# Projecting, adding and storing each group inside the recurrence in place of after it

## The chip, the cores and the metric

The kernel runs on one core of a Trainium2 chip. The metric is the device time of one execution in microseconds (us). A profile of one execution gives the trace. TensorE (PE, its weight loads PEld) does the matrix products, VectorE (DVE) and ScalarE (ACT) the elementwise work, GpSimd (POOL) writes the descriptors of the indirect gathers, and SyncE (SP) issues the plain loads and stores. Engines meet through semaphores.

## The reference

A graph layer over 6250 nodes with 128 features. Each node has 32 neighbours, and an LSTM runs over them in order. Its last hidden state is projected and added to the node's own features.

```
h = relu(layernorm(x))
seq = h[col].reshape(6250, 32, 128)
for t in range(32):
    i, f, g, o = split(seq[:, t] @ w_ih.T + hid @ w_hh.T + b_ih + b_hh)
    c = sigmoid(f) * c + sigmoid(i) * tanh(g)
    hid = sigmoid(o) * tanh(c)
out = x + hid @ w_lin.T + b_lin
```

## The kernel before

The nodes lie in 13 groups: twelve of 512 nodes (four tiles of 128) and a tail of 106 (group 12, `BIG`). First a table with the input part of the gates of every node, `gate_table` (2 KB a row), is written to DRAM. Then each step of the recurrence gathers one row of it for each node.

The recurrence runs in two halves, objects of the class `Batch`. `first_half` holds groups 0 to 5, `second_half` groups 6, 7, 8, the tail, 9, 10 and 11 in this order; the first half does all its 32 steps before the second begins. One group in one step is a unit. The body of a half's loop is two steps long, so k runs over 12 or 14 units, and the last step of a half is k from `width` on in its last pass. The first pass and the last are written out, those between are a loop (`passes`).

Each engine has its own program, in the order of the units:

- GpSimd (L376, the tail L363) issues four indirect gathers for each unit, of 128 rows each, into one of six slots of `rows`. It waits until the slot's last rows have been used (`rows_used`) and, at each step's first unit, for the indices of the step (`idx_loaded`).
- TensorE (`gate_sums`) transposes the rows into four PSUM banks, one for each gate (L500), and adds the recurrent part (L513 to L515, the tail L509). Units alternate between PSUM banks 0 to 3 and 4 to 7. Order in a unit: the rows of the candidate and the forget gate, their recurrent parts, the rows of the input and the output gate (ahead of these last, `output_bank_free` waits until the unit two before has left the output bank), their recurrent parts. In the first step there is no recurrent part, and a unit is only twelve transposes.
- ScalarE does the sigmoids (L617) and tanhs (L625, L653).
- VectorE does, for each unit, the input part (L816), `new_cell` (L829) and `new_h` (L843), then the forget part of the next unit (L823) and, but in the last step, the low half of h (L848). In the last step `new_h` writes h into `cell`.
- SP loads the indices of a step (`load_steps`, L308), each when the rows of an earlier step have been used.

After both halves come the projections of all 13 groups. TensorE takes one group after the other, with eight matmul instructions for a full group, into PSUM bank g % 8 (L568), after waits for nearly the last `new_h`. VectorE adds each from PSUM to `x_sb`, which holds x + b_lin (L878), and SP stores each (L318, the tail L321) as 256 KB in rows of 512 bytes. SP then waits for all stores.

Of the kernel before, what the change touches and what calls it, by code (L numbers as in the profile page):

```python
# [32 lines left out]
class Batch:  # L33
# [7 lines left out]
    def __init__(self, groups, tail_group, n_steps, before):  # L41
        self.groups, self.tail_group, self.before = groups, tail_group, before
        self.width = len(groups)
        self.full_width = sum(g != tail_group for g in groups)
        self.body = 2 * self.width
        self.passes = n_steps // 2
        past = [(b.width, b.full_width) for b in before]
        self.unit0 = n_steps * sum(w for w, _ in past)
        self.full0 = n_steps * sum(f for _, f in past)
        self.recurrent0 = (n_steps - 1) * sum(w for w, _ in past)  # L50
        self.split0 = (n_steps - 1) * sum(f for _, f in past)

    def group(self, k):
        return self.groups[k % self.width]
# [29 lines left out]
def lstm_gnn(nc, x, steps, w_ih_t, w_hh_t, b_ih, b_hh, w_lin_t, b_lin, out):  # L84
# [31 lines left out]
    with ExitStack() as ctx:  # L116
# [123 lines left out]
        def is_split(b, i, k):  # L240

            return not (b.is_tail(k) or b.last_step(i, k))

        def two_before(b, i, k):

            if k >= 2:
                return b, i, k - 2
            if not (isinstance(i, int) and i == 0):
                return b, i - 1, b.body + k - 2
            return (batches[0], batches[0].passes - 1, batches[0].body + k - 2) if b is batches[1] else None  # L250
# [22 lines left out]
        def _(sp):  # L273
# [24 lines left out]
            def load_steps(b, i):  # L298
                for s in range(2):
                    if isinstance(i, int) and i == 0 and s == 0 and not b.before:  # L300
                        continue


                    wait_from_one(sp, rows_used, b.fulls(i, b.width * s) - b.full_width)
                    if b.tail_group in b.groups:
                        wait_from_one(sp, tail_used, 2 * i + s - 1)
                    t = 2 * i + s
                    sp.dma_start(step_idx[:, s, :], steps[bass.ds(t, 1), :, :].rearrange("a p n -> p (a n)")  # L308
                                 ).then_inc(idx_loaded[s], 16)

            passes(sp, load_steps)


            for g in range(GROUPS):
                sp.wait_ge(out_ready, g + 1)
                n0, t0 = g * W, g * TPG
                if g < BIG:
                    sp.dma_start(out[n0:n0 + W, :].rearrange("(n p) d -> p n d", p=P), x_sb[:, t0:t0 + TPG, :]  # L318
                                 ).then_inc(out_stored, 16)
                else:  # L320
                    sp.dma_start(out[n0:n_nodes, :], x_sb[0:tail, full_tiles, :]).then_inc(out_stored, 16)  # L321
            sp.wait_ge(out_stored, 16 * GROUPS)

        @block.gpsimd
# [60 lines left out]
        def _(pe):  # L385
# [79 lines left out]
            def cell_banks_free(b, i, k):  # L465
# [6 lines left out]
                else:  # L472
                    pe.wait_ge(cell_ready, past[0].recurrents(*past[1:]) + 1)

            def output_bank_free(b, i, k):

                past = two_before(b, i, k)
                if past is None:
                    return
                if is_split(*past):  # L480
                    pe.wait_ge(h_lo_ready, past[0].splits(*past[1:]) + 1)
# [3 lines left out]
            def gate_sums(b, i):  # L485
                for k in range(b.body):
                    if not b.before and b.first_step(i, k):
                        continue
                    g, s = b.group(k), k // b.width
                    is_tail, first_step = b.is_tail(k), b.first_step(i, k)  # L490
                    base, n = 4 * (k % 2), width(g)
                    unit = b.units(i, k)
                    slot = b.fulls(0, k) % SLOTS
# [62 lines left out]
            passes(pe, gate_sums)  # L556


            for g in range(GROUPS):

                pe.wait_ge(h_computed, n_units - 1 if g < 4 else n_units)
                b = first_half if g < half else second_half
                pe.wait_ge(h_computed, b.units(b.passes - 1, b.width + b.groups.index(g)) + 1)

                wait_from_one(pe, out_ready, g - 7)
                for j in range(TPG if g < BIG else 1):
                    m = P if g < BIG else tail
                    last = nc.tensor.matmul(ps[0:m, g % 8, j * dim:(j + 1) * dim], cell[:, g, j * P:j * P + m],  # L568
                                            w_lin_sb[:, :], start=(j == 0), stop=True, skip_group_check=True)
                last.then_inc(projected, 1)  # L570

        @block.scalar
        def _(act):
# [104 lines left out]
        def _(dve):  # L678
# [166 lines left out]
            def low_h(b, i, k):  # L845
# [2 lines left out]
                nc.vector.tensor_tensor(h_lo[:, g, :], ps[:, 4 * (k % 2) + OUTPUT, :], h_hi[:, g, :].bitcast(F32),  # L848
                                        ALU.subtract).then_inc(h_lo_ready, 1)

            def updates(b, i):
                first_pass = isinstance(i, int) and i == 0 and not b.before
                for k in range(b.body):
# [2 lines left out]
                    input_part_of(b, i, k)  # L856
                    if not b.first_step(i, k):
                        new_cell(b, i, k)
                    new_h(b, i, k)
                    following = next_unit(b, i, k)  # L860
                    if following and not following[0].first_step(*following[1:]):
# [6 lines left out]
                    add_b_lin(BIG)  # L868

            passes(dve, updates)  # L870


            dve.wait_ge(residual_ready, GROUPS)
            for g in range(GROUPS):
                dve.wait_ge(projected, g + 1)
                tiles = slice(g * TPG, g * TPG + TPG) if g < BIG else slice(full_tiles, n_tiles)
                m, c = (P, TPG) if g < BIG else (tail, 1)
                nc.vector.tensor_tensor(x_sb[0:m, tiles, :],  # L878
                                        ps[0:m, g % 8, 0:c * dim].rearrange("p (a d) -> p a d", a=c),
                                        x_sb[0:m, tiles, :], ALU.add).then_inc(out_ready, 1)  # L880


_OUT = ((6250, 128), "float32")
# [38 lines left out]
```

## Time and profile before

| | us |
|---|---|
| median of 3 runs | 2056.0 (2055.19 to 2057.07) |
| the profiled execution | 2056.6 |
| its span, first to last instruction | 2054.3 |
| mean granted TensorE clock | 0.989 of full |
| busy: PE, ACT, POOL, DVE | 93%, 71%, 74%, 67% of the span |

Busy shares are means over the set-up, the recurrence and the end, which have different limits. The time of the profiled execution stands beside the median, so a sum made on its span can be carried over.

### The profile page before, as it was taken

The numbers are of one execution on the slowest core, as the hardware profiler recorded it, in microseconds if no ns is written. First come the engines' busy times: TensorE is split into PE (matmuls) and PEld (weight loads), VectorE is DVE, ScalarE is ACT, GpSimd is POOL, SyncE is SP. The second block draws the span as 40 slices with busy tenths as digits, with TensorE's granted clock in tenths as the row PEclk, the third lists the DMA queues.
The fourth block names the chain that finished last, engine by engine and source line by source line (L and its number), as shares of the span: only waits on it lengthen the run. The fifth ranks groups of instructions, "written<-read, shape, count | busy, mean of one in ns | idle before, by whom it ended". The sixth has DMA issues, their size and how long they took to land.

```text
span 2054.3 us, 34463 instructions
## 1 busy us (share of the span) xinstructions
PE 1904.2 (93%) x11178; PEld 1540.9 (75%) x11178; DVE 1369.8 (67%) x2292; ACT 1456.1 (71%) x2547; POOL 1517.1 (74%) x1598
## 2 busy tenths in 40 slices
PE   8899999999999999999879999999999999999998
PEld 3478777777777777777667778777778777777777
DVE  8777666666666666666556666666666666666665
ACT  4667777777777777777667777777777777777764
POOL 4677777777777777777777777777777777777773
PEclk9999999999999999999989999999999999999999
DMA  7566767767766766667677776767777776676775
GB/s 262 195 207 211 211 210 211 210 211 211 210 211 210 212 209 211 211 210 212 203 213 205 208 203 201 210 204 207 204 202 209 203 204 206 204 207 204 200 211 169
DMA packets 165546, 426.88 MB, mean 208 GB/s; under 512 B 47497, under 2 KB 60126, under 8 KB 165514
## 3 DMA queue, kind: packets, MB, share of 16 engines
q0 software_dynamic: 136064, 405.08, 66.5%
q1 hardware_dynamic: 29300, 21.14, 3.3%
q8 instruction: 16, 0.26, 0.0%
q10 hardware_dynamic: 150, 0.27, 0.0%
q14 instruction: 16, 0.13, 0.0%
HBM read 410.28 MB, written 16.00 MB: 208 GB/s over the span
## 4 chain that ended last, share of the span: by engine, by line
POOL 58%; issue 20%; PE 12%; DMA 5%; DVE 4%; POOLq 1%; ACT 1%; SPq 0%; DVEq 0%; ACTq 0%
POOL rows L376 55%; PE ps L500 5%; DMA rows<-gate_table,step_idx 4%; POOL tail_rows L363 2%; PE ps L515 2%; PE ps L514 2%; PE ps L513 2%; DVE rows L731 1%; PE ps L568 1%; POOLq L373 0%; DVE h_lo L848 0%; DVE x_sb L787 0%; DVE moments L692 0%; DVE stats L685 0%; ACT cell L625 0%
## 5 line engine op out<-in xcount | busy, mean ns | idle before, releaser
L376 POOL DMA_INDIRECT rows<-gate_table,step_idx x1512 | 1432.4, 947 | 464.3 <-issue 448.7
L500 PEld LDWEIGHTS ps<-ident,rows 128*128 128x128 f32 x6024 | 689.9, 142 | 278.0 <-issue 151.7
L500 PE MATMUL ps<-ident,rows 128*128 128x128 f32 x6024 | 805.8, 277 | 98.9 <-DMA rows<-gate_table,step_idx 89.2
L617 ACT ACTIVATE ps<-ps,bias_cols 128x512 f32<-128x512 f32 (+1 forms) x1235 | 776.7, 634 | 122.5 <-PE ps L515 107.2
L513 PE MATMUL ps<-h_hi,w_hh_hi 128*128 128x512 f32 x1488 | 649.8, 437 | 0.0
L515 PE MATMUL ps<-h_hi,w_hh_lo 128*128 128x512 f32 x1488 | 589.6, 396 | 0.0
L514 PE MATMUL ps<-h_lo,w_hh_hi 128*128 128x512 f32 x1488 | 588.1, 395 | 0.0
L653 ACT ACTIVATE tanh_c<-cell 128x512 f32<-128x512 f32 x416 | 252.1, 606 | 392.6 <-DVE cell L829 384.4
L843 DVE TENSOR_TENSOR ps<-ps,tanh_c 128x512 f32<-128x512 f32 x372 | 260.3, 700 | 281.9 <-ACT tanh_c L653 281.9
L823 DVE TENSOR_TENSOR ps<-ps,cell 128x106 f32<-128x106 f32 (+1 forms) x403 | 268.5, 666 | 208.8 <-ACT ps L617 208.7
L515 PEld LDWEIGHTS ps<-h_hi,w_hh_lo 128*128 128x128 f32 x1488 | 280.4, 188 | 65.1
L816 DVE TENSOR_TENSOR input_part<-ps,cell 128x106 f32<-128x106 f32 (+1 forms) x403 | 264.1, 655 | 80.9 <-ACT ps L617 78.6
L513 PEld LDWEIGHTS ps<-h_hi,w_hh_hi 128*128 128x128 f32 x1488 | 283.0, 190 | 33.0
L514 PEld LDWEIGHTS ps<-h_lo,w_hh_hi 128*128 128x128 f32 x1488 | 283.7, 191 | 31.6
L829 DVE TENSOR_TENSOR cell<-ps,input_part 128x106 f32<-128x106 f32 (+1 forms) x403 | 265.7, 659 | 41.9
L625 ACT ACTIVATE cell<-ps,bias_cols 128x512 f32<-128x512 f32 x416 | 270.1, 649 | 27.2 <-PE ps L515 13.5
L848 DVE TENSOR_TENSOR h_lo<-ps,h_hi 128x512 fp32r<-128x512 f32 x372 | 253.6, 682 | 27.8 <-ACT h_hi L658 27.8
L658 ACT ACTIVATE h_hi<-ps 128x512 fp32r<-128x512 f32 x372 | 221.4, 595 | 10.1 <-DVE ps L843 10.0
L363 POOL DMA_INDIRECT tail_rows<-gate_table,step_idx x32 | 50.0, 1563 | 9.7 <-issue 9.7
L404 PE MATMUL ps<-w_ih_sb,feat 128*128 128x512 f32 (+1 forms) x98 | 51.9, 634 | 1.3 <-ACT feat L599 1.3
L500 PE MATMUL ps<-ident,tail_rows 106*128 106x106 f32 x127 | 24.7, 277 | 29.5 <-DMA tail_rows<-gate_table,step_idx 29.5
L500 PEld LDWEIGHTS ps<-ident,tail_rows 106*128 106x128 f32 x127 | 16.1, 147 | 43.3 <-issue 35.6
(56 smaller groups left out, 358.2 us busy)
## 6 DMA issues: line engine op xcount, KB each, us to landing
rows<-gate_table,step_idx POOLq DMA_INDIRECT x1512, 3.6
gate_table<-rows SPq DMA_DIRECT2D x48, 256.0 KB, 2.0
out<-x_sb SPq DMA_DIRECT2D x12, 256.0 KB
x_sb<-x SPq DMA_DIRECT2D x3, 768.0 KB, 8.5
step_idx<-steps SPq DMA_DIRECT2D x64, 24.5 KB
x_sb<-x SPq DMA_DIRECT2D x1, 512.0 KB, 5.6
tail_rows<-gate_table,step_idx POOLq DMA_INDIRECT x32
cell<-x,step_idx POOLq DMA_INDIRECT x24, 3.4
```

Source lines behind the costliest of these rows:

```text
L376: pool.indirect_dma_start(rows[:, slot, j, :], None, table, bass.IndirectOffsetOnAxis(ap=step_idx[:, s, g * TPG + j:g * TPG + j + 1].bitca ...
L500: last = nc.tensor.matmul(ps[:, base + q, j * P:j * P + m], src[:, q * hid:(q + 1) * hid], ident[0:m, 0:m], start=(j == 0), stop=first_ste ...
L513: nc.tensor.matmul(acc, hi, h_hi[:, g, 0:n], start=False, stop=False, skip_group_check=True)
L514: nc.tensor.matmul(acc, hi, h_lo[:, g, 0:n], start=False, stop=False, skip_group_check=True)
L515: return nc.tensor.matmul(acc, lo, h_hi[:, g, 0:n], start=False, stop=True, skip_group_check=True)
L617: return nc.scalar.activation(ps[:, 4 * (k % 2) + q, 0:width(b.group(k))], ps[:, 4 * (k % 2) + q, 0:width(b.group(k))], ACT.Sigmoid, bias= ...
L625: nc.scalar.activation(cell[:, GROUPS + k % 2, 0:n], ps[:, 4 * (k % 2) + CAND, 0:n], ACT.Tanh, bias=bias_cols[:, CAND:CAND + 1]).then_inc( ...
L816: product = nc.vector.tensor_tensor(input_part[:, buf, 0:n], gate, cand, ALU.mult)
L823: nc.vector.tensor_tensor(gate, gate, cell[:, g, 0:n], ALU.mult).then_inc(forget_part_done, 1)
L829: nc.vector.tensor_tensor(cell[:, g, 0:n], ps[:, 4 * buf + FORGET, 0:n], input_part[:, buf, 0:n], ALU.add).then_inc(cell_ready, 1)
L843: nc.vector.tensor_tensor(dst, gate, tanh_c[:, buf, 0:n], ALU.mult).then_inc(h_computed, 1)
L848: nc.vector.tensor_tensor(h_lo[:, g, :], ps[:, 4 * (k % 2) + OUTPUT, :], h_hi[:, g, :].bitcast(F32), ALU.subtract).then_inc(h_lo_ready, 1)
```

## The change

The projection of a group, its add and its store move out of the block at the end. TensorE does the projection of a unit of a half's last step just ahead of the gate sums of the unit two later (`project`), into that unit's own output gate bank, which that later unit will use next. VectorE adds it one unit later, between `new_cell` and `new_h` (`add_projection`). SP stores the first half's six groups behind the two index loads of the second half's first pass, and the second half's seven behind all loads. Only the last two projections and the last add stand behind the recurrence.

```diff
+    def place(self, k):
+        return sum(b.width for b in self.before) + k % self.width
...
+        def one_before(b, i, k):
+            if k >= 1:
+                return b, i, k - 1
+            if not (isinstance(i, int) and i == 0):
+                return b, i - 1, b.body - 1
+            return (batches[0], batches[0].passes - 1, batches[0].body - 1) if b is batches[1] else None
...
-            passes(sp, load_steps)
-            for g in range(GROUPS):
-                sp.wait_ge(out_ready, g + 1)
+                if b.before and isinstance(i, int) and i == 0:
+                    for k in range(first_half.width):
+                        store_group(first_half, k)
+
+            def store_group(b, k):
+                g = b.group(k)
+                sp.wait_ge(out_ready, b.place(k) + 1)
...
+            passes(sp, load_steps)
+            for k in range(second_half.width):
+                store_group(second_half, k)
             sp.wait_ge(out_stored, 16 * GROUPS)
...
+            def project(b, k):
+                g, bank = b.group(k), 4 * (k % 2) + OUTPUT
+                pe.wait_ge(h_computed, b.units(b.passes - 1, k) + 1)
+                for j in range(TPG if g < BIG else 1):
+                    m = P if g < BIG else tail
+                    last = nc.tensor.matmul(ps[0:m, bank, j * dim:(j + 1) * dim], cell[:, g, j * P:j * P + m],
+                                            w_lin_sb[:, :], start=(j == 0), stop=True, skip_group_check=True)
+                last.then_inc(projected, 1)
...
             def output_bank_free(b, i, k):
                 past = two_before(b, i, k)
                 if past is None:
                     return
+                if past[0].last_step(*past[1:]):
+                    pe.wait_ge(out_ready, past[0].place(past[2]) + 1)
+                    return
...
                     is_tail, first_step = b.is_tail(k), b.first_step(i, k)
+                    past = two_before(b, i, k)
+                    if past and past[0].last_step(*past[1:]):
+                        project(past[0], past[2])
...
-            for g in range(GROUPS):
-                pe.wait_ge(h_computed, n_units - 1 if g < 4 else n_units)
...
-                wait_from_one(pe, out_ready, g - 7)
-                for j in range(TPG if g < BIG else 1):
-                    m = P if g < BIG else tail
-                    last = nc.tensor.matmul(ps[0:m, g % 8, j * dim:(j + 1) * dim], cell[:, g, j * P:j * P + m],
...
-                last.then_inc(projected, 1)
+            for k in range(second_half.body - 2, second_half.body):
+                project(second_half, k)
...
+            def add_projection(b, k):
+                g = b.group(k)
+                dve.wait_ge(projected, b.place(k) + 1)
+                tiles = slice(g * TPG, g * TPG + TPG) if g < BIG else slice(full_tiles, n_tiles)
+                m, c = (P, TPG) if g < BIG else (tail, 1)
+                nc.vector.tensor_tensor(x_sb[0:m, tiles, :],
+                                        ps[0:m, 4 * (k % 2) + OUTPUT, 0:c * dim].rearrange("p (a d) -> p a d", a=c),
+                                        x_sb[0:m, tiles, :], ALU.add).then_inc(out_ready, 1)
...
                     if not b.first_step(i, k):
                         new_cell(b, i, k)
+                    past = one_before(b, i, k)
+                    if past and past[0].last_step(*past[1:]):
+                        if past[0].place(past[2]) == 0:
+                            dve.wait_ge(residual_ready, GROUPS)
+                        add_projection(past[0], past[2])
                     new_h(b, i, k)
...
             passes(dve, updates)
-            dve.wait_ge(residual_ready, GROUPS)
-            for g in range(GROUPS):
-                dve.wait_ge(projected, g + 1)
...
-                                        ps[0:m, g % 8, 0:c * dim].rearrange("p (a d) -> p a d", a=c),
-                                        x_sb[0:m, tiles, :], ALU.add).then_inc(out_ready, 1)
+            add_projection(second_half, second_half.body - 1)
```

## Rows read from the trace of the kernel before

**Rows 1.** Head of the page, and its chain that ended last.

```profile
span 2054.3 us, 34463 instructions
...
POOL 58%; issue 20%; PE 12%; DMA 5%; DVE 4%; POOLq 1%; ACT 1%; SPq 0%; DVEq 0%; ACTq 0%
```

**Rows 2.** Costliest groups: busy us, mean ns | idle before and its releasers.

```profile
L376 POOL DMA_INDIRECT rows<-gate_table,step_idx x1512 | 1432.4, 947 | 464.3 <-issue 448.7 <-PE ps L500 11.3 <-DMA step_idx<-steps 4.3
```

**Rows 3.** Chain that ended last, in order of time: start us, us, what.

```profile
2016.75 5.92 DMA rows<-gate_table,step_idx
...
2022.71 1.09 PE ps L500 x8
...
2025.20 0.87 PE ps L500 x8
...
2036.53 10.73 PE ps L568 x96
```

**Rows 4.** Timeline of SP's queue at the end: start, us, what.

```profile
2040.12 9.62 SPq L318 DMA_DIRECT2D out<-x_sb  x12
2050.16 0.43 SPq L321 DMA_DIRECT2D out<-x_sb  x1
```

**Rows 5.** Windows at the end: busy us of each engine, PEclk, DMA share, GB/s.

```profile
2041.00:2052.00 11.00, 6.47 (x58) 6.26 (x57) 6.33 (x11) 0.00 (x0) 0.00 (x0) 0.98 1.00 284
2052.00:2053.00 1.00, 0.00 (x0) 0.00 (x0) 0.00 (x0) 0.00 (x0) 0.00 (x0) 0.50 0.30 61
```

**Rows 6.** Waits of SP's queue: us in total, times, longest.

```profile
SPq L116 <- DMA out<-x_sb: 3.3, 1, 3.3
```

**Rows 7.** Timeline of VectorE at the end, with the idle time before each.

```profile
2032.82 0.69 DVE L829 TENSOR_TENSOR cell<-ps,input_part 128x512 f32<-128x512 f32 x1
...
2038.81 0.69 DVE L843 TENSOR_TENSOR cell<-ps,tanh_c 128x512 f32<-128x512 f32 x1 [0.76 <-ACT tanh_c L653]
2039.41 4.99 DVE L878 TENSOR_TENSOR x_sb<-ps,x_sb 128x512 f32<-128x512 f32 x8
```

**Rows 8.** Groups of instructions by form: the projections and their adds.

```profile
L568 PE MATMUL ps<-w_lin_sb,cell 128*128 128x128 f32 x96 | 10.9, 275 | 0.0
...
L878 DVE TENSOR_TENSOR x_sb<-ps,x_sb 128x512 f32<-128x512 f32 x12 | 7.7, 685 | 0.8 <-PE ps L568 0.8
```

**Rows 9.** DMA issues: count, KB each, median us to landing.

```profile
gate_table<-rows SPq DMA_DIRECT2D x48, 256.0 KB, 2.0
```

**Rows 10.** Timeline of TensorE in the second half's last step.

```profile
2014.33 1.03 PE L500 MATMUL ps<-ident,rows 128*128 128x128 f32 x8
...
2020.27 0.40 PE L500 MATMUL ps<-ident,tail_rows 106*128 106x106 f32 x2 [1.26 <-DMA tail_rows<-gate_table,step_idx]
...
2022.71 1.09 PE L500 MATMUL ps<-ident,rows 128*128 128x128 f32 x8 [0.96 <-DMA rows<-gate_table,step_idx]
...
2034.11 1.03 PE L500 MATMUL ps<-ident,rows 128*128 128x128 f32 x8
```

**Rows 11.** Timeline of VectorE in the same step: new_h of group 8.

```profile
2021.30 0.69 DVE L843 TENSOR_TENSOR cell<-ps,tanh_c 128x512 f32<-128x512 f32 x1 [0.76 <-ACT tanh_c L653]
```

**Rows 12.** Timeline of TensorE in the second half's first step.

```profile
1019.76 1.86 PE L500 MATMUL ps<-ident,rows 128*128 128x128 f32 x12 [2.82 <-DMA rows<-gate_table,step_idx]
...
1041.94 2.82 PE L500 MATMUL ps<-ident,rows 128*128 128x128 f32 x12 [3.17 <-DMA rows<-gate_table,step_idx]
```

**Rows 13.** Window of one step of the second half.

```profile
1060.00:1092.00 32.00, 30.33 (x190) 25.08 (x188) 21.60 (x35) 24.07 (x45) 24.30 (x26) 1.00 0.71 207
```

**Rows 14.** Windows after the change of halves.

```profile
1019.00:1020.00 1.00, 0.24 (x2) 0.24 (x3) 0.50 (x1) 0.47 (x1) 0.72 (x1) 1.00 0.71 172
...
1024.00:1025.00 1.00, 0.00 (x0) 0.00 (x0) 0.40 (x1) 0.00 (x0) 0.69 (x2) 0.50 0.28 59
...
1026.00:1027.00 1.00, 1.00 (x7) 1.00 (x6) 0.00 (x0) 0.84 (x2) 0.69 (x2) 0.50 1.17 106
...
1049.00:1051.00 2.00, 2.00 (x9) 1.62 (x8) 0.00 (x0) 1.35 (x3) 1.39 (x3) 0.50 0.69 221
```

More of the change, by code:

```diff
@@ L556, in _ @@
             passes(pe, gate_sums)
-            for g in range(GROUPS):
-                pe.wait_ge(h_computed, n_units - 1 if g < 4 else n_units)
-                b = first_half if g < half else second_half
-                pe.wait_ge(h_computed, b.units(b.passes - 1, b.width + b.groups.index(g)) + 1)
-                wait_from_one(pe, out_ready, g - 7)
-                for j in range(TPG if g < BIG else 1):
-                    m = P if g < BIG else tail
-                    last = nc.tensor.matmul(ps[0:m, g % 8, j * dim:(j + 1) * dim], cell[:, g, j * P:j * P + m],
-                                            w_lin_sb[:, :], start=(j == 0), stop=True, skip_group_check=True)
-                last.then_inc(projected, 1)
+            for k in range(second_half.body - 2, second_half.body):
+                project(second_half, k)
         @block.scalar
@@ L870, in _ @@
             passes(dve, updates)
-            dve.wait_ge(residual_ready, GROUPS)
-            for g in range(GROUPS):
-                dve.wait_ge(projected, g + 1)
-                tiles = slice(g * TPG, g * TPG + TPG) if g < BIG else slice(full_tiles, n_tiles)
-                m, c = (P, TPG) if g < BIG else (tail, 1)
-                nc.vector.tensor_tensor(x_sb[0:m, tiles, :],
-                                        ps[0:m, g % 8, 0:c * dim].rearrange("p (a d) -> p a d", a=c),
-                                        x_sb[0:m, tiles, :], ALU.add).then_inc(out_ready, 1)
+            add_projection(second_half, second_half.body - 1)
 _OUT = ((6250, 128), "float32")
```

## The prediction, made before the result was known

> **What bounds the kernel now.** I read the page first, then the last 55 us in order of time, then the stretch around the change of halves.
>
> The span of the profiled execution is 2054.3 us, its run took 2056.6 us (2.3 us lie outside the span) and the median of the runs is 2056.0, 0.6 us below the profiled one. All sums are made on the span; 2.3 is added and 0.6 taken off at the end. Two kernels of this length can be told apart from about 0.2% on, 4.1 us.
>
> The chain that ended last is GpSimd's for most of the span: 58% GpSimd and 20% "issue" [rows 1]. That is the gather: 1512 descriptor-writing instructions of 0.947 us with 0.30 us between two of them, so 1.25 us for 128 rows and 5.0 us for a group of 512 nodes; what stands in front of them is nearly all "issue", and TensorE's release of a slot only 11.3 us in all [rows 2]. TensorE needs less: its last three groups take 2036.53 - 2022.71 = 13.8 us, 4.6 each [rows 3]. So through nearly the whole run TensorE trails the gathers and has about 0.4 us to spare in each group; work added to it there costs nothing as long as GpSimd isn't held. Only the end is different. The chain in order of time leaves the gathers at the landing at 2022.67, then follows TensorE through groups 9, 10 and 11, then 10.7 us of projections (L568) [rows 3]. What sets the end after that is the stores: SP issues 13 of them from 2040.12 to 2050.59 [rows 4], the DMA engines run full (share 1.00, 284 GB/s) from 2041 to 2052 and 0.30 of the next us [rows 5], and SP waits 3.3 us for them, until 2053.9 [rows 6]. From the start of the last new_h (2038.81, [rows 7]) to the end of the span are 15.5 us.
>
> **What the change does to the end.** Twelve of the thirteen groups leave this stretch. What follows the last new_h then is a single serial chain:
> - new_h itself 0.69 [rows 7], and 0.04 us to wake TensorE (landing at 2022.67, first matmul at 2022.71 [rows 3]).
> - One group's projection: 96 matmul instructions took 10.9 us [rows 8], 0.114 each; a group has 8, so 0.91. The engine starts from standing, which cost 1.09 - 0.87 = 0.22 us in the eight transposes of [rows 3], and the last matmul ends 0.16 us after its slot (0.275 - 0.114). Together 1.3 us.
> - The add: 0.69 [rows 8]. Its form (one operand in PSUM, one in SBUF) is that of the multiplies around it.
> - The store of 256 KB alone. No row shows one alone. From below: the table stores of the same size took 2.0 us to land [rows 9]. From above: data moved from 2041 on, 0.9 us after the first issue; 256 KB at 284 GB/s are 0.92; between the end of the stream (2052.3) and SP's waking (2053.9) lie 1.6 us; together 3.4. I take 3.2, nearer to the second, which is the same tile in the same direction with the same 512-byte rows.
> - 0.4 us from SP's waking to the end of the span.
>
> Sum 0.69 + 0.04 + 1.3 + 0.69 + 3.2 + 0.4 = 6.3 us in place of 15.5: 9.2 us less. The Trainium skill (DMA: Bandwidth & Descriptors, Anatomy of one DMA) puts a DMA at about 2 us of fixed cost, most of it the write's receipt, plus its bytes at 436 GB/s; as an estimate from that page this store would take 2.6 us and the gain be 0.6 us larger. [...]
>
> **What it adds before the end.** In the last step the projections of groups 6, 7, 8, the tail and 9 now stand in TensorE's queue ahead of the gate sums of groups 8, tail, 9, 10 and 11. They are 4 x 0.91 + 2 x 0.114 = 3.9 us. Step by step:
> - Group 6, before group 8 (2014.33): TensorE runs back to back there [rows 10], so group 8 ends 0.9 later, at 2019.8, and its h, before at 2021.99 [rows 11], comes at 2022.9.
> - Group 7, before the tail: 2019.8 to 2020.7. TensorE stood idle for the landing of the tail until 2020.27 [rows 10], so only 0.4 is lost; the tail ends about 2022.2.
> - Group 8, before group 9: the wait for h of group 8 is the one that the change adds to the path. It ends at 2022.9, the projection takes 1.1 from standing, and group 9's transposes begin at 2024.0. They are warm now, so they end 1.1 us later than before.
> - The tail's two matmuls, 0.2, and group 9's projection, 0.9 (its h is ready well ahead): both full price, as TensorE has no gap from 2022.71 on.
>
> TensorE's last gate sum, and with it the last new_h, comes 1.1 + 0.2 + 0.9 = 2.2 us later. From below it is 3.9 less all of TensorE's idle time in this stretch, 1.26 + 0.96 [rows 10]: 1.7. From above the whole 3.9.
>
> Behind each added wait: on TensorE the next group's gate sums, counted above. On VectorE new_h waits behind the add. The add starts after new_cell, in front of new_h, where VectorE stands 0.76 us for ScalarE's tanh [rows 7, 11]; back to back operations start 0.61 apart ((4.99 - 0.69) / 7 in [rows 7]), so the 0.69 fit. If that cover were gone it would be 0.6 for each of the last three groups. The output bank's release now waits for that add: after group 10's new_cell (2032.82, [rows 7]) the add would end 1.3 later, at 2034.1, and TensorE comes to group 11's output transposes, the second four of the eight begun at 2034.11, at about 2034.6 [rows 10], later still behind a projection. Only the tail may wait, some 0.9, and that ends before group 8's h arrives. On SP the six stores of the first half stand ahead of the index load of the second half's third step; they need h of the last of these groups, near 1017, and its add; the load waits for TensorE's whole first step, until about 1045 (the last twelve transposes of that step begin at 1041.94, [rows 12]), in any case.
>
> **At the change of halves** six projections (5.5 us of TensorE) and 1.5 MB of stores (6 x 0.92 us of all engines) are added. TensorE stands idle for some 3 us before nearly every short group there (2.82 and 3.17 in [rows 12]), so it swallows the first; the DMA engines run at a share of 0.71 [rows 13], so the second is drained in about 19 us. Gathers that land late are made up by TensorE's 0.4 us a group. GpSimd is up to six groups ahead by its slots and doesn't wait on either. Cost 0; with that cover gone, up to 5.5.
>
> In the last step the stores of groups 6, 7 and 8 share the engines with gathers. The row of group 9 landed at 2022.67 and is needed at 2024.0; two stores ahead of it (1.84) would make it 0.5 late. The Trainium skill (the same page, Issuing engines are not separate DMA queues) says that DMAs of all issuers interleave on the same 16 engines, which speaks against stores in this place; by that rule the 0.5 is paid, and the gain would be 6.5 in place of 7.0.
>
> **The sum.** 9.2 - 2.2 = 7.0: span 2047.3, run 2049.6, median 2049.0, 0.34% faster.
>
> **Rivals.**
> - *TensorE pays in full* (no change that can be told). The projections use none of the idle time (3.9), group 9 lands late (0.5), and the last projection, after some 2 us of standing, runs at 1.2 GHz (0.9 more). Then 9.2 - 5.3 = 3.9: 2052.1. For it: GpSimd's pace leaves TensorE little, and the clock had fallen by 1024, after a stand of 2.82 us before 1019.76 [rows 12, 14]. Against: it was still at full speed in the us after that stand, and the stand here is shorter. 0.14.
> - *Gathers are held* (no change that can be told). GpSimd's gathers are kept back by the stores beside them, 0.92 for each of the nine before 2027: 8.3 more, 2057.3. Against: while the DMA share swung from 0.28 to 1.17 within 3 us [rows 14], each gather in the trace still took 0.95 and stood 0.30 behind the last; "issue" is all that [rows 2] has to show. 0.04.
> - *The lower clock stays* (slower). After the change of halves TensorE ran at 1.2 GHz for much of the time up to 1051 [rows 14] and was back at 2.4 by 1060 [rows 13]. Should the added stops hold it there, a group takes about 9 us (twice 4.6, an estimate) against GpSimd's 5.0, and once the slots' lead is used (about four groups) each further group costs 4 us. From the seventh group on the kernel is slower by more than 0.2%; at eight it is 2049 + 16 = 2065. For it: late landings lengthen the stands. Against: the projections fill part of the same stands. 0.04.
> - The forecast, a gain of 4.1 to 9.4 us: 0.78.
>
> **Numbers.** The forecast's own bounds are 1.7 and 3.9 for the shift, 2.0 and 3.4 for the store: 9.2 + 1.2 - 1.7 = 8.7 and 9.0 - 3.9 = 5.1, with 0.9 for the clock 4.2. So 2047.3 to 2051.8; the runs of one kernel spread by 1 us to each side. I give 2046.5 to 2052.3. Faster 0.79, same 0.16, slower 0.05.
>
> **What would show it.** Right: no L568 block after the last gate sum but 8 instructions there and 8 after the last new_h; the first half's six out stores between 1010 and 1035; gathers still 0.30 us apart; in the last step TensorE standing for VectorE's h before group 9; about 2.7 us from the last new_h to SP's last issue and about 3.6 from there to the end. Wrong: a GpSimd wait on TensorE or on an index load beyond 0.3 us after 1030, TensorE at 1.2 GHz past 1060, VectorE standing for the projection in front of new_h, or a DMA share of 1.00 for several us after the last new_h.

## The result, and the profile after

The changed kernel takes 2047.3 us (median of 6 runs, 2046.69 to 2048.32) where the kernel before took 2055.8 in the same comparison (6 runs, 2054.63 to 2057.07): ratio 0.9959, 95% interval 0.9947 to 0.9972. The forecast was 2049.0 in a range of 2046.5 to 2052.3. The profiled execution took 2047.35 us and spans 2045.1, so 2.25 us lie outside the span as before, and the span is 9.2 us shorter. The mean granted TensorE clock is 0.989 in both.

Head of the page and its chain of the changed kernel, against [rows 1]: GpSimd and "issue" keep their shares, and PE loses one in a hundred.

```profile
span 2045.1 us, 34450 instructions
...
POOL 58%; issue 20%; PE 11%; DMA 5%; DVE 4%; ACT 1%; POOLq 1%; SPq 0%; DVEq 0%; ACTq 0%
```

The timeline of VectorE at the end of the changed kernel (start, us, and in brackets the idle time before and who ended it), against [rows 7]:

```profile
2038.27 0.69 DVE L852 TENSOR_TENSOR cell<-ps,input_part 128x512 f32<-128x512 f32 x1
2038.88 0.68 DVE L880 TENSOR_TENSOR x_sb<-ps,x_sb 128x512 f32<-128x512 f32 x1
2039.72 0.69 DVE L866 TENSOR_TENSOR cell<-ps,tanh_c 128x512 f32<-128x512 f32 x1 [0.16 <-ACT tanh_c L676]
2041.66 0.69 DVE L880 TENSOR_TENSOR x_sb<-ps,x_sb 128x512 f32<-128x512 f32 x1 [1.25 <-PE ps L498]
```

The second row is group 10's add, in the place where VectorE stood for ScalarE's tanh: the stand is 0.16 in place of 0.76, and new_h (L866) still begins 1.45 us after new_cell (L852), as in the kernel before (2037.36 and 2038.81 there). The last row is the only add behind the recurrence.

TensorE in the last step of the changed kernel, the transposes (L533) and the projections (L498), against [rows 10]:

```profile
2008.40 1.09 PE L533 MATMUL ps<-ident,rows 128*128 128x128 f32 x8 [0.21 <-DMA rows<-gate_table,step_idx]
...
2012.99 1.05 PE L498 MATMUL ps<-w_lin_sb,cell 128*128 128x128 f32 x8
2013.87 1.04 PE L533 MATMUL ps<-ident,rows 128*128 128x128 f32 x8
...
2018.39 1.05 PE L498 MATMUL ps<-w_lin_sb,cell 128*128 128x128 f32 x8
2019.28 0.35 PE L533 MATMUL ps<-ident,tail_rows 106*128 106x106 f32 x2
...
2020.74 0.31 PE L533 MATMUL ps<-ident,tail_rows 106*128 106x106 f32 x1 [0.57 <-DVE x_sb L880]
...
2021.59 1.16 PE L498 MATMUL ps<-w_lin_sb,cell 128*128 128x128 f32 x8
2022.59 1.04 PE L533 MATMUL ps<-ident,rows 128*128 128x128 f32 x8
...
2040.47 1.16 PE L498 MATMUL ps<-w_lin_sb,cell 128*128 128x128 f32 x8 [2.15 <-DVE cell L866]
```

The projections of groups 6, 7 and 8 stand at 2012.99, 2018.39 and 2021.59. The tail's last transpose waits 0.57 us for the add that frees its output bank, and then TensorE waits for group 8's h (its new_h starts at 2020.84 and takes 0.69) before it can project group 8 and begin group 9 at 2022.59. Group 9 no longer stands for its rows, as it did for 0.96 in [rows 10]; its rows have landed by then.

The chain that ended last in the changed kernel, in order of time (start us, us, what), against [rows 3]:

```profile
2004.78 3.57 DMA rows<-gate_table,step_idx
2008.40 1.09 PE ps L533 x8
...
2020.84 0.70 DVE cell L866
2021.59 1.16 PE ps L498 x8
...
2040.47 1.17 PE ps L498 x8
2041.66 0.69 DVE x_sb L880
```

It leaves the gathers at group 7's landing, 14 us earlier than in [rows 3], and passes through group 8's new_h and projection to TensorE's last gate sums.

The end in windows of half a us (us; busy time and count of PE, PEld, DVE, ACT, POOL; granted clock; DMA share; GB/s), against [rows 5]:

```profile
2043.00:2043.50 0.50, 0.00 (x0) 0.00 (x0) 0.00 (x0) 0.00 (x0) 0.00 (x0) 0.50 0.35 104
2043.50:2044.00 0.50, 0.00 (x0) 0.00 (x0) 0.00 (x0) 0.00 (x0) 0.00 (x0) 0.50 0.96 291
2044.00:2044.50 0.50, 0.00 (x0) 0.00 (x0) 0.00 (x0) 0.00 (x0) 0.00 (x0) 0.50 0.44 129
2044.50:2045.10 0.60, 0.00 (x0) 0.00 (x0) 0.00 (x0) 0.00 (x0) 0.00 (x0) 0.50 0.00 0
```

SP issues the last store from 2042.38 to 2042.76. Its wait for it, against [rows 6] (us in total, times, longest):

```profile
SPq L120 <- DMA out<-x_sb: 1.9, 1, 1.9
```

So SP wakes at 2042.76 + 1.9 = 2044.66, and the span ends 0.4 us later, at 2045.1. The eleven us of a full DMA stream of [rows 5] have shrunk to about one us in which 256 KB move. From the start of the last new_h to the end are 2045.1 - 2039.72 = 5.38 us, in place of 15.5: 10.1 us less. The last new_h itself starts 0.9 us later in the span than in [rows 7]. 10.1 - 0.9 = 9.2.

At the change of halves, SP's queue of the changed kernel (start, us, what) shows the six new stores ahead of the index load, as the diff has them. The load ends late in both kernels, since it waits for TensorE's first step:

```profile
1014.87 0.33 SPq L320 DMA_DIRECT2D step_idx<-steps  x1
1015.24 6.30 SPq L331 DMA_DIRECT2D out<-x_sb  x6
1044.38 0.37 SPq L320 DMA_DIRECT2D step_idx<-steps  x1
```

With these stores beside the gathers the DMA share is 1.07 over 1017 to 1025, and TensorE's first groups of the second half wait longer for their rows. Timeline of TensorE there, against [rows 12]:

```profile
1021.61 1.53 PE L533 MATMUL ps<-ident,rows 128*128 128x128 f32 x12 [1.19 <-DMA rows<-gate_table,step_idx]
1027.75 2.82 PE L533 MATMUL ps<-ident,rows 128*128 128x128 f32 x12 [4.61 <-DMA rows<-gate_table,step_idx]
...
1041.84 2.28 PE L533 MATMUL ps<-ident,rows 128*128 128x128 f32 x12 [2.51 <-DMA rows<-gate_table,step_idx]
...
1046.81 1.97 PE L533 MATMUL ps<-ident,rows 128*128 128x128 f32 x8 [2.69 <-DMA rows<-gate_table,step_idx]
```

The second of these groups begins 2.7 us later than the same one before (1025.01 there, after a stand of 3.38). By 1041.84 nothing of it is left (1041.94 in [rows 12]). GpSimd never waited for any of it: in all of 1030 to 2040 its waits on TensorE come to 8.8 us in 29 pieces, the longest 0.3.

### The profile page after: what moved, and what is told of

The parts are those of the page before. It is cut to its first block, busy times and chain, and to the rows that moved or that the text cites. A ratio compares the mean times of both kernels' runs of the same rounds, so it can differ in the third digit from the quotient of the medians.

```text
span 2045.1 us, 34450 instructions
## 1 busy us (share of the span) xinstructions
PE 1903.9 (93%) x11178; PEld 1544.7 (76%) x11178; DVE 1367.9 (67%) x2292; ACT 1455.4 (71%) x2547; POOL 1517.1 (74%) x1598
## 4 chain that ended last, share of the span: by engine, by line
POOL 58%; issue 20%; PE 11%; DMA 5%; DVE 4%; ACT 1%; POOLq 1%; SPq 0%; DVEq 0%; ACTq 0%
POOL rows L393 55%; PE ps L533 5%; DMA rows<-gate_table,step_idx 4%; POOL tail_rows L380 2%; PE ps L546 2%; PE ps L547 2%; PE ps L548 2%; DVE rows L754 1%; POOLq L390 0%; DVE h_lo L871 0%; DVE x_sb L810 0%; DMA gate_table<-rows 0%; DVE cell L852 0%; DVE stats L708 0%; ACT ps L640 0%
## 5 line engine op out<-in xcount | busy, mean ns | idle before, releaser
L533 PE MATMUL ps<-ident,rows 128*128 128x128 f32 x6024 | 806.2, 277 | 95.6 <-DMA rows<-gate_table,step_idx 87.7
L533 PEld LDWEIGHTS ps<-ident,rows 128*128 128x128 f32 x6024 | 691.5, 142 | 269.5 <-issue 141.6
L866 DVE TENSOR_TENSOR ps<-ps,tanh_c 128x512 f32<-128x512 f32 x372 | 260.2, 700 | 281.4 <-ACT tanh_c L676 281.4
L852 DVE TENSOR_TENSOR cell<-ps,input_part 128x106 f32<-128x106 f32 (+1 forms) x403 | 265.8, 659 | 41.9
L533 PE MATMUL ps<-ident,tail_rows 106*128 106x106 f32 x127 | 24.7, 276 | 24.2 <-DMA tail_rows<-gate_table,step_idx 23.6
L533 PEld LDWEIGHTS ps<-ident,tail_rows 106*128 106x128 f32 x127 | 16.2, 147 | 37.6 <-issue 34.7
```

The source lines that it names most:

```text
L533: last = nc.tensor.matmul(ps[:, base + q, j * P:j * P + m], src[:, q * hid:(q + 1) * hid], ident[0:m, 0:m], start=(j == 0), stop=first_ste ...
L852: nc.vector.tensor_tensor(cell[:, g, 0:n], ps[:, 4 * buf + FORGET, 0:n], input_part[:, buf, 0:n], ALU.add).then_inc(cell_ready, 1)
L866: nc.vector.tensor_tensor(dst, gate, tanh_c[:, buf, 0:n], ALU.mult).then_inc(h_computed, 1)
```

## The experiments

The gathers begin up to 1 us earlier or later from one execution to the next (the first one at 74.65 to 76.46 us in these runs), so two traces are compared best by distances from the start of the **last gather**, which GpSimd's even pace fixes. Two columns of this table carry the argument: from the last gather to the last new_h (what the projections cost) and from there to the end (what the drain costs). The runs are explained below it.

| run | last gather | last new_h | span | gather to new_h | new_h to end |
|---|---|---|---|---|---|
| before, profile above | 2026.76 | 2038.81 | 2054.3 | 12.05 | 15.49 |
| b1, before again | 2027.30 | 2038.58 | 2054.2 | 11.28 | 15.62 |
| changed | 2026.68 | 2039.72 | 2045.1 | 13.04 | 5.38 |
| a1, changed again | 2026.56 | 2039.64 | 2045.0 | 13.08 | 5.36 |
| e1, all stores last | 2025.87 | 2039.12 | 2055.6 | 13.25 | 16.48 |
| e2, first half only | 2026.55 | 2037.90 | 2047.5 | 11.35 | 9.60 |
| e4, stores in last steps | 2027.76 | 2041.46 | 2047.0 | 13.70 | 5.54 |
| b3, before, tail of 128 | 2006.56 | 2017.21 | 2032.8 | 10.65 | 15.59 |
| e3, changed, tail of 128 | 2007.65 | 2021.36 | 2026.7 | 13.71 | 5.34 |
| e6, e3 with a split end | 2006.41 | 2020.05 | 2024.5 | 13.64 | 4.45 |

**b1 and a1: both kernels once more.** No edit; each is one further profile.

> The kernel before, unchanged, one more execution. The prediction put the last step's shift of TensorE at 2.2 us; the trace of the changed kernel shows the last new_h 12.1 us after the start of GpSimd's last gather... against 11.1 to 12.05 by the same measure before, so about 0.9. Theory A: the profile of before happened to have TensorE late in the last step (a stretch at the lower clock near 1990), so group 8 seemed to have no slack. Then this execution shows group 7 starting 2 us or more ahead of the tail's gather (1.3 in the first profile, 2.6 in the changed kernel), and TensorE standing for rows of group 7 or 8. Rival B: before, TensorE is always late there; then group 7 starts about 1.3 us ahead of the tail's gather again. Both: last new_h at the same distance from the last gather as in the first profile, within 0.3 us.

> The changed kernel, unchanged, one more execution. Theory A: the last new_h lies 0.8 to 1.2 us further from the last gather than before, the end from it takes 5.4 us again, the time is 2046 to 2048.5. Rival B (the shift is what was predicted and the first profile was lucky): 2 us or more further, time 2048 to 2050.

Measured: 2056.45 us (b1) and 2047.25 (a1). The changed kernel repeats itself within 0.04 us in both columns. The kernel before does not: 11.28 in place of 12.05. The claim that its last new_h would stand at the same distance within 0.3 missed. What held is the claim on group 8. Timeline of TensorE in b1's last step, groups 7, 8 and 9, against [rows 10]:

```profile
2009.24 1.09 PE L500 MATMUL ps<-ident,rows 128*128 128x128 f32 x8 [0.37 <-DMA rows<-gate_table,step_idx]
...
2014.89 1.09 PE L500 MATMUL ps<-ident,rows 128*128 128x128 f32 x8 [0.88 <-DMA rows<-gate_table,step_idx]
...
2022.49 1.09 PE L500 MATMUL ps<-ident,rows 128*128 128x128 f32 x8 [0.98 <-DMA rows<-gate_table,step_idx]
```

Here TensorE has time to spare ahead of every group, also ahead of group 8 (0.88), where [rows 10] had shown none. Group 7 begins 3.84 us after its last gather starts (2005.40) in b1 and 3.62 after in the changed kernel (2004.78, 2008.40), but 4.93 after in the first profile of before (2004.88, 2009.81): there TensorE came to the last step 1.1 to 1.3 us late, and had no stand left before group 8. One more thing differs: group 9's rows landed 5.92 us after their gather in [rows 3] and 5.2 in b1 (2017.29 to 2022.49), and this makes the 0.77 between the two distances. The lateness itself does not reach the end, since group 9 stands for its rows in both (0.96 and 0.98). Where the lateness began can be read, though it was not tested. Windows of the first profile of before, 20 us earlier:

```profile
1990.00:1992.00 2.00, 1.94 (x9) 1.94 (x10) 1.34 (x4) 0.85 (x4) 1.70 (x2) 0.55 0.71 215
1992.00:1994.00 2.00, 2.00 (x7) 1.49 (x7) 0.06 (x1) 0.69 (x1) 1.39 (x3) 0.60 0.76 225
```

The granted clock is 0.55 and 0.60 there (near the lower of the two levels, 1.2 GHz), after TensorE had stood 0.90 us for rows at 1990.06. In b1 it is 1.00 in both windows, although TensorE had stood 0.95 us for rows there too, at 1990.30. In e2 below it is 0.50 and 0.69, and TensorE again comes to group 8 late and without a stand. What decides in which execution this happens is not shown.

**e1: the projections moved, no store moved.**

```diff
-                if b.before and isinstance(i, int) and i == 0:
-                    for k in range(first_half.width):
-                        store_group(first_half, k)
...
             passes(sp, load_steps)
+            sp.wait_ge(out_ready, GROUPS)
+            for k in range(first_half.width):
+                store_group(first_half, k)
             for k in range(second_half.width):
                 store_group(second_half, k)
```

> The changed kernel, but SP starts no store until the last add is done, so all 13 stores stand at the end; projections and adds stay inside the recurrence. Theory A (what left the end is the drain of the stores; the projections stood in its shadow): the stream of 3.2 MB at 284 GB/s takes 11.3 us from about 2043.3, and the span ends at 2055 to 2057, so no gain on the kernel before, ratio 0.9995 to 1.0015. Rival C (the projections at the end, 10.7 us in the chain, were the cost): the stores cost little more than one, span 2047 to 2049, ratio about 0.9965.

Measured: 2058.64 us (10 runs) against 2055.79 (15 runs), ratio 1.0017, interval 1.0007 to 1.0027. The profiled span is 2055.6. TensorE, VectorE and the last new_h do as in the changed kernel (13.25 against 13.04), but the whole gain is gone: the span is as expected, and the ratio lies a little above the expected 0.9995 to 1.0015. SP's queue at e1's end:

```profile
2041.78 6.89 SPq L328 DMA_DIRECT2D out<-x_sb  x9
2048.72 0.79 SPq L331 DMA_DIRECT2D out<-x_sb  x1
2049.55 2.79 SPq L328 DMA_DIRECT2D out<-x_sb  x3
```

Thirteen stores, 3.2 MB, stand behind the last add, and the end is 16.48 us after the last new_h. The time that the projections took in the kernel before had been spent beside the first stores, so moving the projections alone is worth nothing; what the change removes is the drain of the stores.

**e2: only the first half's six groups moved.** The second half's seven are projected, added and stored at the end, as all thirteen were before.

```diff
-                if past[0].last_step(*past[1:]):
+                if past[0] is first_half and past[0].last_step(*past[1:]):
                     pe.wait_ge(out_ready, past[0].place(past[2]) + 1)
...
-                    if past and past[0].last_step(*past[1:]):
+                    if past and past[0] is first_half and past[0].last_step(*past[1:]):
                         project(past[0], past[2])
...
-            for k in range(second_half.body - 2, second_half.body):
-                project(second_half, k)
+            for k in range(second_half.width):
+                pe.wait_ge(h_computed, n_units - 1 if k < 4 else n_units)
+                project(second_half, k + second_half.width, k)
```

(VectorE's side has the same condition, and the seven projections at the end take banks 0 to 6.)

> Only the first half's six groups are moved; the second half's seven are projected, added and stored behind the recurrence as before. Theory A: the change of halves costs nothing and the last step is as before, so the last new_h comes at its old distance from the last gather; the stream at the end is 1.63 MB, 5.7 us, in place of 11.3: span 2047.5 to 2049.5, a gain of 5 to 6.8 us on before, ratio 0.9967 to 0.9976. Rival D (the six stores and projections at the change of halves hold the gathers or TensorE for good, and the measured gain is what is left): gain under 4 us. Rival C (projections bound): the gain is 6 x 0.9 = 5.4, which this run does not tell from A; the other one does.

Measured: 2049.83 us (6 runs), ratio 0.997, interval 0.9957 to 0.9982: 6.0 of the 8.5 us. The end of e2, VectorE's timeline:

```profile
2037.90 0.69 DVE L868 TENSOR_TENSOR cell<-ps,tanh_c 128x512 f32<-128x512 f32 x1 [0.76 <-ACT tanh_c L678]
2038.51 3.87 DVE L883 TENSOR_TENSOR x_sb<-ps,x_sb 128x512 f32<-128x512 f32 x7
```

Without projections in the last step the last new_h is back at 11.35 from the last gather, where b1 had 11.28, although TensorE comes to the last step late here (group 7 begins 4.6 us after its last gather starts, without a stand). So the six projections and 1.5 MB of stores at the change of halves cost nothing that reaches the end. The seven projections of the second half cost 13.04 - 11.35 = 1.7 us and give back 9.60 - 5.38 = 4.2.

**e4: the first half's stores later.** They are moved from the change of halves to behind the last index load; everything else is the changed kernel.

```diff
-                if b.before and isinstance(i, int) and i == 0:
-                    for k in range(first_half.width):
-                        store_group(first_half, k)
...
             passes(sp, load_steps)
+            for k in range(first_half.width):
+                store_group(first_half, k)
             for k in range(second_half.width):
```

> The changed kernel, but the first half's six stores stand behind SP's last index load, so they go out together near 1970, beside the gathers of the last two steps, where TensorE has little time left to make up for late rows. Theory A (stores beside gathers delay only landings, GpSimd keeps its 0.30 us between two gathers): some rows near 1975 land up to 4 us late, TensorE makes most of it up in the two stands of each step; the last new_h stays 13.0 to 14 us behind the start of the last gather (13.0 in the changed kernel), span 2045 to 2046.5, ratio to before 0.9955 to 0.9965. Rival G (gathers are held by stores, 0.92 us each): the last gather itself starts 5.5 us later, span 2050 to 2051, ratio about 0.998.

Measured: 2049.07 us (6 runs) against 2055.87 (9 runs), ratio 0.9965, interval 0.9953 to 0.9978; profiled span 2047.0, a little above what was expected. The six stores start at 1971.99. Windows of e4 just after them:

```profile
1978.00:1980.00 2.00, 0.00 (x0) 0.00 (x0) 1.14 (x3) 0.84 (x2) 1.59 (x2) 1.00 1.04 353
1980.00:1982.00 2.00, 1.86 (x12) 1.69 (x13) 0.58 (x1) 0.03 (x1) 1.56 (x1) 1.00 1.09 383
```

TensorE then stands 2.62 us for rows (until 1980.13), and has made it up by 1991.46, where it stands 0.69 us for rows again. GpSimd's timeline in e4 over the same stretch:

```profile
1976.44 0.95 POOL L392 DMA_INDIRECT rows<-gate_table,step_idx  x1 [0.30 <-PE ps L532]
1977.70 0.94 POOL L392 DMA_INDIRECT rows<-gate_table,step_idx  x1 [0.30 <-issue]
1978.94 0.95 POOL L392 DMA_INDIRECT rows<-gate_table,step_idx  x1 [0.30 <-issue]
```

The pace of 1.25 us is untouched at a DMA share of 1.04 to 1.09. So the rival that gathers are held by stores falls where it was given its best chance; stores only make rows land later. Of the 1.9 us by which this span is longer than the changed kernel's, 1.1 is in the start of the last gather (GpSimd was 1.05 behind before the stores began, at the tail's gather, 1948.27 against 1947.22) and 0.66 in the distance from it to the last new_h: group 7's rows, gathered at 2005.85, more than 30 us after the six stores were issued, landed 4.2 us after their gather in place of 3.6. Why is not shown.

**e3 and b3: the tail's gather over 128 rows.** In the changed kernel (e3) and in the kernel before (b3) the tail's gather also fetches 22 padding rows, which nothing reads.

```diff
-                            tail_rows[0:tail, s, :], None, table,
+                            tail_rows[:, s, :], None, table,
                             bass.IndirectOffsetOnAxis(
-                                ap=step_idx[0:tail, s, full_tiles:full_tiles + 1].bitcast(U32), axis=0),
+                                ap=step_idx[:, s, full_tiles:full_tiles + 1].bitcast(U32), axis=0),
```

> The changed kernel with one more edit: the tail's gather takes 128 rows in place of 106 (the last 22 are padding and not used). In the traces the 106-row gather takes GpSimd 1.56 us against 0.95 for 128 rows, and its rows land 8 to 9 us after its start against 3.6. Theory A (GpSimd's descriptor writing sets the time until the last gather, TensorE follows): 32 x 0.61 = 19.6 us off the second half, span about 2025.5, ratio to before 0.9860 with 0.001 to each side; and TensorE no longer stands for the tail's rows. Rival H (TensorE or the DMA engines would be the next bound almost at once): a gain of 2 to 8 us only. Rival I (the price of 1.56 is not of the odd number of rows): no change from the changed kernel, 0.9959.

> The kernel before with the same 128-row tail gather. Theory A: the same 19.6 us, span about 2034.7, ratio 0.9905; the difference to the changed kernel with this edit is again 8.5 to 9.5 us, since what the change takes away (the drain at the end) does not depend on the tail's rows. Rival: the difference shrinks to about 7, as the projections in the last step lose the stand that hid them, when the tail's rows land early.

Measured: e3 2028.58 us (4 runs) against 2055.87 (9 runs), ratio 0.9866, interval 0.9849 to 0.9882; b3 2034.91 (4 runs), ratio 0.9897, interval 0.988 to 0.9913. The tail's gather in the groups of the changed kernel, and then of e3 (count, busy us, mean ns):

```profile
L380 POOL DMA_INDIRECT tail_rows<-gate_table,step_idx x32 | 50.0, 1562 | 9.7 <-issue 9.7
```

```profile
L380 POOL DMA_INDIRECT tail_rows<-gate_table,step_idx x32 | 30.2, 945 | 9.7 <-issue 9.7
```

More rows take less time: 0.945 us in place of 1.562, 32 x 0.617 = 19.7 us of GpSimd's chain, of which 18.4 reach the end of e3. The change itself is worth less without the slow tail: the spans differ by 6.1 us, b3 to e3 (timed 6.3), not 9.2, so the theory's 8.5 to 9.5 missed and its rival's "about 7" was nearer. (By the two distances of the table it is 7.2; e3's gathers began 1.04 us later than b3's, 76.46 against 75.42.) b3's TensorE shows why:

```profile
1995.14 1.09 PE L500 MATMUL ps<-ident,rows 128*128 128x128 f32 x8 [1.52 <-DMA rows<-gate_table,step_idx]
...
1999.74 0.35 PE L500 MATMUL ps<-ident,tail_rows 106*128 106x106 f32 x2
...
2001.00 1.13 PE L500 MATMUL ps<-ident,rows 128*128 128x128 f32 x8
```

The tail's rows land early enough, and from group 8 (1995.14) on TensorE doesn't stand again. With no gap left after that, the projections cost 13.71 - 10.65 = 3.06 of their 3.9 us, in place of the 1.0 to 1.8 above.

**e6: e3 with the last group in two halves.** The last new_h, projection, add and store are done over two tiles each, so that the first half's store starts earlier.

```diff
+            for e, bank in enumerate((4 * (k % 2) + FORGET, 4 * (k % 2) + OUTPUT)):
+                pe.wait_ge(h_computed, n_units + e)
+                for j in range(2 * e, 2 * e + 2):
+                    last = nc.tensor.matmul(ps[:, bank, j * dim:(j + 1) * dim], cell[:, g, j * P:(j + 1) * P],
+                                            w_lin_sb[:, :], start=(j == 2 * e), stop=True, skip_group_check=True)
+                last.then_inc(projected, 1)
...
+                    for c in (slice(0, 2 * P), slice(2 * P, 4 * P)):
+                        nc.vector.tensor_tensor(cell[:, g, c], ps[:, 4 * buf + OUTPUT, c], tanh_c[:, buf, c], ALU.mult
+                                                ).then_inc(h_computed, 1)
```

> The changed kernel with the 128-row tail gather, and the last group's chain cut in two halves of 256 nodes: new_h, projection (second bank), add and store each in two pieces, so that one engine's half stands beside the other's. Theory A: 0.35 from new_h, 0.3 from the add, about 0.3 from the smaller last store: the end from the start of the last new_h falls from 5.4 to about 4.5 us, span 0.9 below the kernel with the 128-row tail gather alone; too small for the timed ratio (0.0004), to be read in the trace. Rival: the last store's time is mostly fixed, then 0.6.

Measured: 2027.42 us (4 runs), ratio 0.9862, interval 0.9845 to 0.9878: the fastest of all, though the timing doesn't tell it from e3. The profile does show it: the end is 4.45 us after the last new_h begins, 0.9 less than e3's 5.34. VectorE at e6's end:

```profile
2020.05 0.76 DVE L881 TENSOR_TENSOR cell<-ps,tanh_c 128x256 f32<-128x256 f32 x2 [0.16 <-ACT tanh_c L689]
2021.28 0.87 DVE L932 TENSOR_TENSOR x_sb<-ps,x_sb 128x256 f32<-128x256 f32 x2 [0.47 <-PE ps L604]
```

The last add ends at 2022.15, 2.1 us after new_h begins; in the changed kernel that took 2.6 (2039.72 to 2042.35), and the last store is half as large.

Not tried: group 8's projection later in its unit, so that group 9's transposes need not wait for group 8's h, and another place for the tail in the order.

## Why the prediction was right, and where its sizes were off

The mechanism was the predicted one: the drain of the stores leaves the end, and what follows the last new_h is one serial chain. e1 shows that the stores are what is gained, and e2 that the change of halves costs nothing at the end. The gain in span was 9.2 us and not 7.0. The 2.2 us are two mis-sized terms, in the same direction. (The medians differ by 8.5, and so do b1 and the changed kernel by the two distances; in the first profile of before, group 9's late rows add the rest.)

- **The end, 6.3 us predicted, 5.38 measured.** Up to the store the sum holds: SP issues 2042.38 - 2039.72 = 2.66 us after new_h starts, where 2.7 were predicted, and 0.4 follow SP's waking. (The projection took 1.16 us and not 1.3: the 0.22 for the start and the 0.16 for the last matmul's end are largely the same time.) The mis-sized term is the store alone, 3.2 us: it took 2044.66 - 2042.38 = 2.3. The prediction took the 1.6 us between 2052.3 and SP's waking in the kernel before [rows 5, 6] for a wait behind the data of any store. But 2052.3 was read from the mean share of a whole us, 0.30. Finer windows of the kernel before show data until nearly 2053.6:

```profile
2052.00:2052.50 0.50, 0.00 (x0) 0.00 (x0) 0.00 (x0) 0.00 (x0) 0.00 (x0) 0.50 0.46 87
2052.50:2053.00 0.50, 0.00 (x0) 0.00 (x0) 0.00 (x0) 0.00 (x0) 0.00 (x0) 0.50 0.14 36
2053.00:2053.50 0.50, 0.00 (x0) 0.00 (x0) 0.00 (x0) 0.00 (x0) 0.00 (x0) 0.50 0.14 43
2053.50:2054.30 0.80, 0.00 (x0) 0.00 (x0) 0.00 (x0) 0.00 (x0) 0.00 (x0) 0.50 0.01 2
```

So most of the 1.6 us moved data, at a share that about two of the 16 DMA engines would give (0.14 x 16 = 2.2). From the last data to SP's waking are 0.3 to 0.4 us (2053.6 to 2053.9), and the same behind the single store (its data ends at about 2044.3). The slow data are probably the tail's store of 53 KB, SP's last there: in the changed kernel that store, issued at 2029.02, shows a share of 0.13 and 38 GB/s from 2030.4 to 2031.2, behind the last gather's rows. What its place at the end costs was not tested by itself; in e1, where it is the tenth of the thirteen, 13.5 us pass from SP's first issue to its waking, and 13.8 in the kernel before. The store's 2.3 us lay near the lower bound, the 2.0 us of the table stores [rows 9], and I had chosen the upper one. The Trainium skill (DMA: Bandwidth & Descriptors, Anatomy of one DMA) gave, by a fit for DMAs issued from GpSimd, an estimate of 2.6 us for this store, nearer to the measured 2.3 than my 3.2. But the trace does not agree with a fixed cost that is mostly the write's receipt: of the 2.3 us, 0.9 lie ahead of the first data, 1.0 in the data and less than 0.4 behind them.
- **The shift of the last new_h, 2.2 us predicted, 1.0 measured** (13.04 against 12.05). The step that failed is "Group 6, before group 8: TensorE runs back to back there". Back to back in one execution was read as no slack, but TensorE was late in that execution. Without the lateness group 6's projection fits into a stand like the 0.88 us that b1 shows ahead of group 8. Group 8's transposes began at 2013.87, where 2015.2 follows from the prediction's step (14.33 + 0.9), its projection at 2021.59 and not 2022.9, and group 9's transposes at 2022.59 and not 2024.0. The parts after that came as sized: the tail's 0.2 and group 9's 0.9. Part of this was luck: both profiles of the changed kernel had a granted clock of 1.00 from 1986 to 1996, and what the shift is when its TensorE comes late, as in the first profile of before and in e2, no run shows. And the 1.0 lies below the prediction's own lower bound of 1.7 because group 9's rows came 0.77 late in the execution that it is measured against. Against b1 and e2 the shift is 13.04 - 11.28 = 1.8 and 13.04 - 11.35 = 1.7, at that bound. For b1 the bound's own working, 3.9 less the idle time, gives the same: 3.9 - (0.88 + 0.37 + 0.98) = 1.7, with the 0.37 us that TensorE stood for the tail's rows.
- **Group 8's h as the new wait** was right: it sets the start of group 9, which no longer waits for rows. The 0.5 us that stores ahead of group 9's rows might cost were not paid, as these rows had landed before TensorE came to them; so the 6.5 us that stood beside the forecast for this case did not come.
- **VectorE's add hidden, the output bank only for the tail**: right. The stand before new_h fell from 0.76 to 0.16, and the tail waited 0.57 (0.9 predicted), ahead of group 8's h.
- **Change of halves at cost 0**: right, with the late landings it allowed for (4.61 us of standing, 3.38 at the same place before) and their recovery. The Trainium skill's rule that DMAs of all issuers interleave on the same engines (the same page, Issuing engines are not separate DMA queues) agrees with the 4.61 here and the 2.62 of e4; neither reached the end.
- **Rivals.** *TensorE pays in full*: no; 1.0 to 1.8 of 3.9, and the last projection, after a stand of 2.15 us, took 1.16 us with a granted clock of 1.00 in 2038 to 2042 (1.31 in e4, where the clock is 0.77 in 2042 to 2044). It came nearer to being true in e3, without the tail's stand: 3.06 of 3.9. *Gathers are held*: no, by e4 and by GpSimd's longest wait of 0.3 us. *The lower clock stays*: no; 0.50 in 1048 to 1051, 0.91 in 1051 to 1060 and 1.00 in 1060 to 1092.

The time fell near the lower end of the range because the store had been priced near its upper bound and the shift came out below its lower one.

## What to carry to other kernels

At the end of a kernel, price the bytes that still have to move, not the engine work in front of them: moving the 10.7 us of projections alone gained nothing (e1), moving 12 of 13 stores with them took 10.1 us from the end. Read an engine's slack from several steps or executions, since one late execution hides it; and when work is moved into a stand, ask what the stand is for, because the same projections cost 1 to 1.8 us beside a slow gather and 3.06 once that gather was mended. Before you price the wait behind a stream, look in fine windows for its last data: what seemed a wait of 1.6 us in windows of one us was mostly data at a share of 0.14, and the wait behind it 0.3 to 0.4.

## What was not expected of the hardware

An indirect gather of 106 rows held GpSimd for 1.562 us and one of 128 rows for 0.945. In the kernels with 106 rows the tail's rows landed 8 to 9 us after the gather began (8.35 in b1), while with 128 the median is 3.6. Nor is it the gather alone: the tail's store, in 106 rows, moved at 38 GB/s and a share of 0.13, where a 256 KB store in 128 rows moved at about 290. No run varied the number of rows further or tested why. Fetching 22 rows that nobody uses makes the kernel before 1.03% faster, and the changed one 1.34% faster than the kernel before. And GpSimd's pace (0.95 us and 0.30 between) did not change at a DMA share above 1.0; only the landings moved: TensorE began up to 2.7 us later on their rows.
